# One extra edge tile per block boundary in the gather of four graph layers, and the order of work around a gated mixture of experts, on one core

## The chip, the cores and the metric

The kernel runs on one core of one Trainium2 chip. The metric is the device time of one execution in microseconds (us). Three runs of the kernel before gave 3297.33, 3298.26 and 3301.16 us; the median is 3298.26 us.

## What is computed

A node matrix x of 1250 x 512 passes four residual blocks, each behind a layer norm. E is 41250 edges, all float32.

```python
# block 1: four graph layers; src, dst are edge lists, dst sorted here
for l in range(4):
    m = relu(x[src] + (edge_attr @ We[l] + be[l]))        # one row of 512 per edge
    agg = segment_sum(m, dst, num_segments=1250)
    h = ((1 + eps[l]) * x + agg) @ W1[l] + b1[l]
    x = relu(relu(batch_norm(h) * gamma[l] + beta[l]) @ W2[l] + b2[l])
# block 2: attention, then y through a dense mixture of 8 experts
gate = softmax(y @ gate_W + gate_b)                        # [1250, 8]
hid = gelu(einsum('nd,edf->nef', y, W1) + b1)              # 512 -> 256, each expert
out = einsum('ned,ne->nd', hid @ W2 + b2, gate)
# block 3: alpha + mean over edges of beta + bias
alpha, beta = xn @ wc, xn @ wn
gamma = segment_sum(beta[dst], src) / counts[:, None]
# block 4: a small row-wise pipeline over a few columns, then the sum
```

## The kernel before

**Blocks and tiles.** The 1250 nodes are NB = 10 blocks of NP = 125. The sorted edges are cut into tiles of P = 128; T0 = 324 tiles hold them with padding, and two tiles make a group, G0 = 162 of them. The tiles of a group are summed into one PSUM bank and the bank is added to the rows of one destination block. Where a new block begins inside a group, the edges of the new block in that group are wanted a second time: so each of the nine inner block boundaries has an extra group, made of the same two tiles read again with other row numbers (`FIX` in `edge_tables`). That gives NG = 171 groups and T = 342 tiles a layer. The nine extra groups stand last.

**One layer's gather (`gine_layers`).** For each tile: POOL issues an indirect DMA that fetches 128 rows of 512 floats (L696) into one of SLOTS = 11 buffers; DVE adds the edge term and takes the maximum (L725, `tile`); ACT makes the one-hot matrix of destinations with two activations (L885, L893); PE multiplies both, two matmul instructions a tile (L962, `sums`). POOL may refill a buffer only when PE has counted `slot_free` for the tile eleven earlier. At the end of a group PE waits for its own matmuls and tells DVE, which adds the bank (L737, `add`), two groups behind its tiles (LAG = 2); there are three banks. In layer 0 the destination's weight sums are made as well: `w_sum` runs six tiles ahead on PE, and DVE reduces the result in two parts (`w_sums`). In layers 1 to 3 PE also counts pairs of (block, source): 90 cells of four pair tiles each, 30 cells a layer. A cell takes the first four of the five or six groups between two entries of `PAIR_AT`; in each of these ACT makes a 128 x 1251 step matrix and a one-hot (L870, L872, L875) and PE runs three bf16 matmuls (L1070); then DVE adds the cell's result (L745, L749), and PE may begin the next cell only after that. ACT has three step buffers. After the last group come the dense matmuls of the layer.

**The mixture (`mixture`).** PE: y (L1650), the gate's product (L1657), then it waits for the softmax, turns the gate (L1684; ACT copies it out at L1716), multiplies it with b2 (L1692; DVE adds at L1751), and then runs a loop of four turns with two experts each: six `hidden` products (L1668; ACT applies gelu, L1728) and ten `outward` products (L1676; DVE adds them with the gate's weight, L1766, three banks). DVE makes `pairs` from the pair counts ahead of the loop (L1756).

**The products behind it (`node_products`).** In a new block of code: SP loads wc, wn and the bias; POOL adds up the ten blocks of `pairs` into `edges_of`, nine instructions (L1799, L1801); DVE makes the norm (`norm_rows`: L104 statistics, L107, L109, the root on ACT, L113, L115 the normed rows); PE turns all of it (L1108, `turn_rows`) after the last normed row, DVE and ACT copying out in turn (L1119, L1827); then the products with wn and wc (L1844). DVE adds the bias (L1816) and alpha (L1820).

Each of these stages is a block of code of its own, and an engine leaves it only when all engines have ended theirs.

## Time and profile before

| | value |
|---|---|
| median of three runs | 3298.26 us |
| time of the profiled execution | 3301.52 us |
| its span, first to last instruction | 3299.6 us |
| PE busy | 2894.1 us (88%) |
| DVE busy | 2112.1 us (64%) |
| ACT busy | 1847.6 us (56%) |
| POOL busy | 1404.2 us (43%) |
| mean granted TensorE clock | 0.955 |
| read from HBM | 393.77 MB |

The shares are means over stages with different limits. A clock of 1.00 is 2.4 GHz and 0.50 is 1.2 GHz. Start times count from the first instruction. A timeline row has the start, the duration of what was merged into it, the engine and line, output and inputs, the number of instructions, and in brackets how long the engine had been idle and what released it. "issue" means that the profile shows no releaser.

### The profile page before, as it was taken

How to read it: one execution, taken by the hardware profiler on the slowest of the kernel's cores; microseconds unless marked ns; L12 is line 12 of the kernel's file. 1: busy time of each engine (PE TensorE's matmuls, PEld its weight loads, DVE VectorE, ACT ScalarE, POOL GpSimd, SP SyncE). 2: the span in 40 equal slices, each digit the busy share in tenths (PEclk: the TensorE clock that was granted, in tenths of full speed). 3: DMA queues.
4: the chain of work that ended last, by engine and by line, in shares of the span. 5: the costliest groups of instructions: out<-in, count | busy, mean ns of one | idle time of the engine just before them, and what ended most of it. 6: DMA issues, size and time to landing. Idle time of an engine off the chain costs nothing. (4 is left out here: it accounts for less than half of the span.)

```text
span 3299.6 us, 35879 instructions
## 1 busy us (share of the span) xinstructions
PE 2894.1 (88%) x8017; PEld 1240.3 (38%) x8017; DVE 2112.1 (64%) x3348; ACT 1847.6 (56%) x4926; POOL 1404.2 (43%) x1542
## 2 busy tenths in 40 slices
PE   3989887799998799999889999869999999996998
PEld 1333333233334333333333333434355554443443
DVE  7888873788985489888388898463555512225142
ACT  4666643899994799997589999423222311111001
POOL 5777760677772377775077777100111100002010
PEclk9999998999999899999999999989899979998995
DMA  6777760777772477775177777210101010000000
GB/s 200 210 210 211 210 174 23 224 207 206 210 210 79 161 205 210 210 207 166 38 241 204 211 210 208 84 45 0 29 16 21 11 65 26 25 25 29 6 22 10
DMA packets 153379, 417.41 MB, mean 127 GB/s; under 512 B 37975, under 2 KB 46634, under 8 KB 152879
## 3 DMA queue, kind: packets, MB, share of 16 engines
q0 software_dynamic: 109632, 358.78, 37.7%
q1 hardware_dynamic: 42210, 53.84, 5.2%
q10 hardware_dynamic: 1338, 2.62, 0.2%
q8 instruction: 67, 1.10, 0.1%
q14 instruction: 132, 1.08, 0.1%
HBM read 393.77 MB, written 16.75 MB: 124 GB/s over the span
## 5 line engine op out<-in xcount | busy, mean ns | idle before, releaser
L696 POOL DMA_INDIRECT gathered_rows<-node_table,src_i x1368 | 1295.3, 947 | 736.3 <-DMA node_table<-xe 305.1
L962 PE MATMUL sum_ps<-gathered_rows,one_hot_dst 128*128 128x512 f32 x2736 | 1334.4, 608 | 100.2 <-PE sum_ps L962 36.9
L725 DVE SCALAR_TENSOR_TENSOR gathered_rows<-we_ps,weight_neg,gathered_rows 128x512 f32<-128x512 f32 x1368 | 975.4, 746 | 170.7 <-DMA gathered_rows<-node_table,src_i 113.3
L962 PEld LDWEIGHTS sum_ps<-gathered_rows,one_hot_dst 128*128 128x128 f32 x2736 | 485.6, 190 | 607.2 <-issue 533.9
L870 ACT ACTIVATE hT<-iota_src_odd,pair_src_neg 128x1251 bf16<-128x1251 int16 x360 | 478.4, 1329 | 89.8 <-PE mm_ps L1070 89.3
L885 ACT ACTIVATE dst_distance<-iota_dst,dst_neg 128x128 f32<-128x128 f32 x1368 | 527.9, 386 | 0.0
L737 DVE TENSOR_TENSOR agg<-sum_ps,agg 125x512 f32 x684 | 468.3, 685 | 76.7 <-PEq L965 71.7
L893 ACT ACTIVATE one_hot_dst<-dst_distance 128x128 f32<-128x128 f32 x1368 | 406.1, 297 | 146.8 <-PE sum_ps L962 140.4
L1070 PE MATMUL mm_ps<-hT 128*128 128x417 bf16 x1080 | 250.6, 340 | 80.1 <-PE sum_ps L962 19.9
L1070 PEld LDWEIGHTS mm_ps<-hT 128*128 128x128 bf16 x1080 | 81.0, 96 | 399.2 <-issue 161.2
L1766 DVE SCALAR_TENSOR_TENSOR x_nodes<-out_ps,gate,x_nodes 125x512 f32<-125x512 f32 x80 | 60.1, 751 | 211.8 <-PE out_ps L1676 211.8
L1521 ACT ACTIVATE probT<-t_ps 125x250 f32<-125x250 f32 (+3 forms) x176 | 75.9, 431 | 180.1 <-PE t_ps L1462 179.9
L1044 PE MATMUL mm_ps<-gine_w,hT 128*125 128x512 f32 x320 | 147.7, 625 | 29.9 <-ACT hT L935 29.9
L1728 ACT ACTIVATE x_normed<-mmm_ps,moe_b_now 128x500 f32<-128x500 f32 (+1 forms) x48 | 29.2, 608 | 244.8 <-PE mmm_ps L1668 244.8
L1799 POOL TENSOR_TENSOR edges_of_source<-pair_counts 125x1251 f32<-125x1251 f32 x1 | 2.8, 2828 | 366.4 <-POOLq L1623 366.4
L875 ACT ACTIVATE hT<-hT,half 128x128 bf16<-128x128 f32 x360 | 144.5, 402 | 11.7
L1014 PE MATMUL mm_ps<-xe,gine_w 128*128 128x500 f32 (+1 forms) x384 | 141.2, 515 | 5.6 <-DVE xe L809 5.6
L749 DVE SCALAR_TENSOR_TENSOR sums_of_pairs<-mm_ps,pair_half_degree,sums_of_pairs 125x1251 f32 x90 | 137.0, 1522 | 12.9 <-DVE pair_half_degree L745 0.8
L1676 PE MATMUL out_ps<-moe_w,x_normed 128*125 128x512 f32 x320 | 139.4, 595 | 4.8 <-ACT x_normed L1728 4.8
L1668 PE MATMUL mmm_ps<-yT,moe_w 128*128 128x500 f32 (+1 forms) x384 | 139.1, 522 | 2.6 <-PE out_ps L1676 2.0
L872 ACT ACTIVATE hT<-iota_dst,pair_dst_neg 128x128 f32<-128x128 f32 x360 | 138.9, 386 | 0.0
L1424 POOL TENSOR_SCALAR_AFFINE_SELECT probT<-probT 125x125 f32<-125x125 f32 x80 | 23.6, 294 | 263.4 <-ACT probT L1521 263.0
(316 smaller groups left out, 2593.0 us busy)
## 6 DMA issues: line engine op xcount, KB each, us to landing
gathered_rows<-node_table,src_i POOLq DMA_INDIRECT x1368, 3.7
node_table<-xe SPq DMA_DIRECT2D x40, 256.0 KB, 2.0
gine_w<-in_L_gnn_W SPq DMA_DIRECT2D x8, 1024.0 KB, 14.3
moe_w<-in_L_ffn_W SPq DMA_DIRECT2D x16, 512.0 KB, 4.4
pair_sums<-sums_of_pairs SPq DMA_DIRECT2D x1, 3127.5 KB, 10.8
pair_sums_in<-pair_sums SPq DMA_DIRECT2D x1, 3127.5 KB, 12.0
q_and_peak<-qT SPq DMA_DIRECT2D x8, 312.5 KB, 3.3
k_and_one<-kT SPq DMA_DIRECT2D x8, 312.5 KB, 4.4
```

Of the source, the lines that this page charges most:

```text
L696: gp.indirect_dma_start(out=rowsb[:, s, :], out_offset=None, in_=k.node_table[:, :], in_offset=bass.IndirectOffsetOnAxis(ap=k.src_i[:, t:t ...
L725: vec.scalar_tensor_tensor(rowsb[:, s, :], we_ps[:], k.weight_neg[:, t:t + 1], rowsb[:, s, :], ALU.mult, ALU.max).then_inc(mixed, 1)
L737: vec.tensor_tensor(into, sum_ps[g % BANKS][0:NP, :], into, ALU.add).then_inc(bank_free, 1)
L870: act.activation(step[:, u % STEPS, :], iota_s[:], ACT.Sign, bias=k.pair_src_neg[:, u:u + 1]).then_inc(pair_ready, 1)
L875: act.activation(pair_hot[:, u % 4, :], pair_away[:, u % 2, :], ACT.Relu, bias=half[:], scale=-0.5).then_inc(pair_ready, 1)
L885: act.activation(away[:, t % 4, :], k.iota_dst[:], ACT.Abs, bias=k.dst_neg[:, t:t + 1]).then_inc(away_set, 1)
L893: act.activation(hot[:, s, :], away[:, (t - 1) % 4, :], ACT.Relu, bias=1.0, scale=-1.0).then_inc(hot_set, 1)
L962: pe.matmul(sum_ps[g % BANKS][:], hot[:, s, :], rowsb[:, s, :], start=(j == 0), stop=(j == TG - 1)).then_inc(slot_free, 1)
L1014: return pe.matmul(mm_ps[m][:, 0:nb * NP], w1[:, kc, m * P:(m + 1) * P], uT[:, kc, b0 * NP:(b0 + nb) * NP], start=(kc == 0), stop=(kc == K ...
L1044: mm = pe.matmul(mm_ps[b % 4][0:NP, :], hT[:, kc, b * NP:(b + 1) * NP], w2[:, kc, :], start=(kc == 0), stop=(kc == KC - 1))
L1070: mm = pe.matmul(mm_ps[1 + n][:, 0:NWC], pair_hot[:, u % 4, :], step[:, u % STEPS, n * NWC:(n + 1) * NWC], start=(j == 0), stop=(j == TPG ...
L1676: last = pe.matmul(out_ps[b % 3][0:NP, :], hidT[:, h, fc, b * NP:(b + 1) * NP], w2[:, h, fc, :], start=(fc == 0), stop=(fc == FC - 1))
```

## The change

- **Edge tiles.** An extra group has one tile instead of two. The tile in which a block begins is fetched again, and nothing else. If the block begins in the second tile of its group, the other rows of that tile still belong to the main group; so the main group's block is now the last block that has begun before its end, and the extra tile carries either the old or the new block (`f_second`, `s_floor`, `fix_in`). The padded tile at the end is dropped as well (TM = 323). T goes from 342 to 332; NG stays 171. The pair tiles are as before.
- **Order.** The extra groups no longer stand last: one follows each sixteenth main group (`group_order`). `COLUMN`, `GROUP_AT`, `FIRST` and `END` say which tile stands where. `PAIR_AT` spreads the 30 cells over NG - 4 instead of NG groups.
- **Weight sums of layer 0** are split at main group 150, with the extra groups in the first part.
- **Mixture.** The loops over experts are written out. `hidden` of expert 0 goes before the gate's transposes and b2. ACT reads b1 directly. DVE makes `pairs` after expert 0, POOL adds `edges_of` after that, still in the mixture, and DVE takes the statistics of each block behind the last expert's addition.
- **Node products.** The turns of a group of blocks begin when its blocks are normed; POOL adds the bias.

```diff
+FIX_TILES = (1, TPG)
-T = NG * TG
+TM = -(-E // P)
+NT = T0 + NB - 1
+FIX_EVERY = 16
+def group_order():
+    groups = []
+    for g in range(G0):
+        groups.append((g, [t for t in range(g * TG, (g + 1) * TG) if t < TM]))
+        r, left = divmod(g + 1, FIX_EVERY)
+        if left == 0 and r < NB:
+            groups.append((G0 + r - 1, [T0 + r - 1]))
+    return groups
+
+ORDER = group_order()
+GROUP_AT = [g for g, _ in ORDER]
+COLUMN = [t for _, tiles in ORDER for t in tiles]
+GROUP_OF = [n for n, (_, tiles) in enumerate(ORDER) for _ in tiles]
+FIRST = [GROUP_OF.index(n) for n in range(NG)]
+T = len(COLUMN)
+END = FIRST[1:] + [T]
...
 # edge_tables, vector: ahead of the tiles' tables
+                ch.step(vec.memset(group_f[:, 0, NB:NB + 1], FAR))
-                for i, n in enumerate(GROUPS):
+                for i, of, n in ((0, 0, 1), (1, 1, TPG), (2, 0, TG)):
...
+                ch.step(vec.scalar_tensor_tensor(f_second[:], f_floor[:, 2:3], -float(TG), f_floor[:, 0:1],
+                                                 ALU.mult, ALU.add))
+                ch.mark(vec.tensor_scalar(f_off[:, 0:1], f_second[:], float(NP), -float(NP), ALU.mult, ALU.add))
+                ch.mark(vec.scalar_tensor_tensor(k.fix_in[:], k.fix_in[:], f_second[0:NB - 1, :],
+                                                 k.ident[0:NB - 1, 0:NB], ALU.mult, ALU.add))
...
 # edge_tables, vector: after fix_set
+                for i, n in enumerate((1, TG)):
+                    ch.mark(vec.tensor_scalar(s_floor_i[:, i, :], start[0:1, 1:NB], 1.0 / (n * P), 0.5 / (n * P) - 0.5,
+                                              ALU.mult, ALU.add))
+                ch.wait()
+                ch.step(vec.tensor_copy(s_floor[:], s_floor_i[:]))
+                ch.step(vec.scalar_tensor_tensor(s_floor[:, 0, :], s_floor[:, 1, :], -float(TG), s_floor[:, 0, :],
+                                                 ALU.mult, ALU.add))
+                ch.step(vec.tensor_tensor(s_floor[:, 0, :], s_floor[:, 0, :], block_no[0:1, :], ALU.add))
+                ch.mark(vec.tensor_scalar(k.block_d[0:1, G0:NG], s_floor[:, 0, :], float(D), -float(D),
+                                          ALU.mult, ALU.add))
...
 # gine_layers
-    PAIR_AT = [i * NG // GPL for i in range(GPL)]
+    PAIR_AT = [i * (NG - 4) // GPL for i in range(GPL)]
+        W0 = 150
+        W_SPLIT = GROUP_AT.index(W0)
...
-                            for t in range(g * TG, (g + 1) * TG):
+                            for t in range(FIRST[g], END[g]):
                                 tile(l, t)
...
 # mixture, tensor
-                with pe.Fori(0, EXPERTS // 2) as q:
...
+                for e in range(EXPERTS):
+                    pe.wait_ge(expert_loaded[e % 2], 32 * (e // 2 + 1))
+                    for j in range(HID):
+                        hidden(e, e % 2, j)
+                    if e == 0:
+                        gate_and_b2()
+                    pe.wait_ge(hid_set, (e + 1) * HID)
+                    for b in range(NB):
+                        outward(e, e % 2, b)
+                    pe.wait_ge(out_ready, NB + (e + 1) * NB)
+                    pe.sem_inc(expert_free, 1)
...
 # mixture, vector
+                        if e == EXPERTS - 1:
+                            vec.wait_ge(added, NB * (e + 1) + b + 1)
+                            vec.bn_stats(k.stats5[:, b, :], k.x[:, b, :]).then_inc(stats_set, 1)
+                    if e == 0:
+                        vec.wait_ge(pairs_loaded, 16)
+                        for b in range(NB):
...
+            @block.gpsimd
+            def _(gp):
+                ch = Chain(gp, edges_steps)
+                gp.wait_ge(pairs_set, 2 * NB)
+                for d in range(1, NB):
+                    ch.step(gp.tensor_tensor(k.edges_of[:], k.pairs[:, 0, :] if d == 1 else k.edges_of[:],
+                                             k.pairs[:, d, :], ALU.add))
...
 # node_products, gpsimd
-                    ch = Chain(gp, pool_steps)
-                    ch.step(gp.tensor_tensor(edges_of[:], pairs[:, 0, :], pairs[:, 1, :], ALU.add))
-                    for d in range(2, NB):
-                        ch.step(gp.tensor_tensor(edges_of[:], edges_of[:], pairs[:, d, :], ALU.add))
+                    gp.wait_ge(loaded, 48)
+                    for b in range(NB):
+                        gp.wait_ge(xn_ready, b + 1)
+                        gp.tensor_tensor(k.x[:, b, :], k.x[:, b, :], bias[0:NP, :], ALU.add).then_inc(biased, 1)
...
 # node_products, tensor
-                    pe.wait_ge(steps, 3 * NB + 2)
-                    turn_rows(pe, tr_ps, k.xn, k.ident, free, ready)
+                    for n, (ci, kc) in enumerate(TURNS):
+                        b0, nb = COLS[ci]
+                        if kc == 0:
+                            pe.wait_ge(xn_ready, b0 + nb)
+                        if n >= 2:
+                            pe.wait_ge(free[n % 2], n // 2)
```

## Rows read from the trace of the kernel before

**Rows 1.** The costliest groups of the page, gathers: busy, mean ns, idle before.

```profile
L696 POOL DMA_INDIRECT gathered_rows<-node_table,src_i x1368 | 1295.3, 947 | 736.3 <-DMA node_table<-xe 305.1
```

**Rows 2.** Timeline of POOL, first and last gather of layers 0 and 1.

```profile
46.43 1.00 POOL L696 DMA_INDIRECT gathered_rows<-node_table,src_i  x1 [0.16 <-issue]
...
477.48 0.95 POOL L696 DMA_INDIRECT gathered_rows<-node_table,src_i  x1 [0.30 <-issue]
587.51 0.94 POOL L696 DMA_INDIRECT gathered_rows<-node_table,src_i  x1 [109.09 <-DMA node_table<-xe]
...
1017.69 0.95 POOL L696 DMA_INDIRECT gathered_rows<-node_table,src_i  x1 [0.30 <-issue]
```

**Rows 3.** Timeline of PE in layer 1, starts of pair cells and groups.

```profile
598.54 0.69 PE L1070 MATMUL mm_ps<-hT 128*128 128x417 bf16 x3 [0.30 <-PE sum_ps L962]
...
643.22 0.70 PE L1070 MATMUL mm_ps<-hT 128*128 128x417 bf16 x3 [0.33 <-PE sum_ps L962]
...
656.07 0.71 PE L1070 MATMUL mm_ps<-hT 128*128 128x417 bf16 x3 [0.50 <-DVE sums_of_pairs L749]
...
671.13 0.70 PE L1070 MATMUL mm_ps<-hT 128*128 128x417 bf16 x3 [0.30 <-PE sum_ps L962]
...
686.07 0.69 PE L1070 MATMUL mm_ps<-hT 128*128 128x417 bf16 x3 [0.30 <-PE sum_ps L962]
...
1026.29 1.96 PE L962 MATMUL sum_ps<-gathered_rows,one_hot_dst 128*128 128x512 f32 x4 [0.30 <-PE sum_ps L962]
```

**Rows 4.** Busy time by window, layer 1's gather: length, PE, PEld, DVE, ACT, POOL, clock, DMA.

```profile
598.54:1028.25 429.71, 387.23 (x1040) 150.16 (x1040) 383.12 (x568) 393.03 (x1022) 315.32 (x333) 1.00 0.73 211
```

**Rows 5.** Timeline of the mixture, from the gate to the second turn of its loop.

```profile
2693.67 0.99 PE L1684 MATMUL pair_ps<-identity,gate 125*8 125x125 f32 x4 [2.09 <-DVEq L1748]
...
2698.02 17.43 PE L1692 MATMUL out_ps<-moe_b,gateT 8*125 8x512 f32 x20 [0.46 <-ACT gateT L1716]
...
2715.38 19.88 PE L1668 MATMUL mmm_ps<-yT,moe_w 128*128 128x500 f32 x48
...
2735.89 9.27 PE L1676 MATMUL out_ps<-moe_w,x_normed 128*125 128x512 f32 x21 [0.64 <-ACT x_normed L1728]
...
2789.20 11.16 PE L1668 MATMUL mmm_ps<-yT,moe_w 128*128 128x500 f32 x26 [0.71 <-PE out_ps L1676]
```

**Rows 6.** PE by window in the mixture: length, busy (instructions), granted clock, DMA.

```profile
2680.00:2692.00 12.00, 11.57 (x57) 0.51 0.01 1
2698.00:2715.00 17.00, 16.98 (x20) 0.50 0.00 0
2720.00:2724.00 4.00, 4.00 (x9) 0.86 0.00 0
```

**Rows 7.** Groups of the last 740 us: the additions of the mixture and POOL's.

```profile
L1766 DVE SCALAR_TENSOR_TENSOR x_nodes<-out_ps,gate,x_nodes 125x512 f32<-125x512 f32 x80 | 60.1, 751 | 211.8 <-PE out_ps L1676 211.8
...
L1801 POOL TENSOR_TENSOR edges_of_source<-edges_of_source,pair_counts 125x1251 f32<-125x1251 f32 x8 | 21.2, 2656 | 0.6
```

**Rows 8.** Timeline between the last expert and the node products.

```profile
3001.59 0.75 DVE L1766 SCALAR_TENSOR_TENSOR x_nodes<-out_ps,gate,x_nodes 125x512 f32<-125x512 f32 x1 [0.97 <-PE out_ps L1676]
...
3002.87 6.03 DVE L104 BATCH_NORM_STATS2 stats<-x_nodes 125x6 f32<-125x512 f32 x10 [0.53 <-PEq L1623]
...
3011.26 18.40 DVE L115 TENSOR_SCALAR x_normed<-x_nodes,mv,rstd 125x512 f32<-125x512 f32 x10
...
3030.93 0.68 DVE L1119 COPY xnT<-ntr_ps 128x500 f32<-128x500 f32 x1 [1.26 <-PE ntr_ps L1108]
...
3039.21 3.67 PE L1844 MATMUL nmm_ps<-wn,xnT 128*125 128x512 f32 x8 [0.51 <-DVE xnT L1119]
```

**Rows 9.** One line's instructions: the same norm in an earlier stage, min/median/max ns.

```profile
L115 DVE TENSOR_SCALAR hx<-x_normed,mv,rstd x10: 539/542/546, 2188.1 to 2220.6; 125x512 f32<-125x512 f32 x10
```

**Rows 10.** Timeline of the end of the edge tables, DVE and ACT.

```profile
43.65 0.18 DVE L555 TENSOR_TENSOR group_in_block<-from_on 128x20 f32<-128x20 f32 x1
...
44.40 0.23 ACT L395 ACTIVATE pair_dst_neg<-fix_ps 128x36 f32<-128x36 f32 x1
```

More of the change, by code:

```diff
@@ L282, in _ @@
                 ch.step(gp.memset(k.fix_in[:], 0.0))
[L283 to L284 removed]
+                for at, of in ((0, -1.0), (1, 1.0)):
+                    ch.step(gp.affine_select(out=k.fix_in[:], in_=k.fix_in[:], compare_op=ALU.not_equal, fill=of,
+                                             base=at, pattern=[[-1, NB]], channel_multiplier=1))
                 gp.sem_inc(consts, 100 - ch.done)
@@ L793, in layer @@
                                     pair_at = pair_block_at(p + PAIR_AT.index(g - LAG - 3))
-                        if first and g == G0 - AHEAD // TG - 1 + LAG:
+                        if first and g == W_BEFORE - 1 + LAG:
                             w_sums(0)
@@ L956, in sums @@
                     pe.wait_ge(bank_free, l * NG + g + 1)
-                    for j in range(TG):
-                        t = g * TG + j
+                    for t in range(FIRST[g], END[g]):
                         s = t % SLOTS
@@ L1617, in mixture @@
         hid_ready, hid_set, out_ready, added = S("hid_ready"), S("hid_set"), S("out_ready"), S("added")
-        centred, b1_set = S("centred"), S("b1_set")
+        centred, stats_set, edges_steps = S("centred"), S("stats5_set"), S("edges_of_steps")
         pairs_loaded, pairs_set = S("pairs_loaded"), S("pairs_set")
-        ITEMS = [("hidden", j) for j in range(HID)] + [("out", b) for b in range(NB)]
         with nc.Block() as block:
@@ L1678, in outward @@
                     last.then_inc(out_ready, 1)
-                pe.wait_ge(gate_set, 1)
-                for b in range(NB):
-                    if b >= 4:
-                        pe.wait_ge(gateT_set, b // 4)
-                    last = pe.transpose(tr_ps[(b // 4) % 2][0:EXPERTS, (b % 4) * NP:(b % 4 + 1) * NP],
-                                        gate[:, b, :], k.ident[0:NP, 0:NP])
-                    if b % 4 == 3 or b == NB - 1:
-                        last.then_inc(gate_turned, 1)
@@ new lines, in _ @@
+                for e in range(EXPERTS):
+                    pe.wait_ge(expert_loaded[e % 2], 32 * (e // 2 + 1))
[8 more added lines that the diff above has]
+                    pe.sem_inc(expert_free, 1)
@@ L1811, in _ @@
                     ch = Chain(vec, steps)
-                    norm_rows(vec, ch, root_ready, root_done, k.x, k.xn, stats, mv, rstd, 1)
+                    for b in range(NB):
+                        ch.mark(vec.bn_aggr(mv[:, b, :], k.stats5[:, b, :]))
+                    ch.wait()
+                    ch.step(vec.tensor_scalar(rstd[:], mv[:, :, 1], LN_EPS, None, ALU.add))
+                    vec.sem_inc(root_ready, 1)
+                    vec.wait_ge(root_done, 1)
+                    ch.step(vec.reciprocal(rstd[:], rstd[:]))
+                    for b in range(NB):
+                        vec.tensor_scalar(k.xn[:, b, :], k.x[:, b, :], mv[:, b, 0:1], rstd[:, b:b + 1],
+                                          ALU.subtract, ALU.mult).then_inc(xn_ready, 1)
                     turned_out(vec, vec.tensor_copy, 0, tr_ps, xnT, free, ready)
-                    vec.wait_ge(loaded, 48)
                     for b in range(NB):
-                        ch.mark(vec.tensor_tensor(k.x[:, b, :], k.x[:, b, :], bias[0:NP, :], ALU.add))
-                    ch.wait()
-                    for b in range(NB):
+                        vec.wait_ge(biased, b + 1)
                         vec.wait_ge(alpha_ready, b + 1)
```

215 lines of the change are left out of this document (102 added, 113 removed).

## The prediction

> **What bounds the kernel now.** I read the page's groups first, then the timelines of POOL and PE in the gather, then the windows, and last the timelines around the mixture.
>
> The gather fills four stretches of some 430 us. A gather costs POOL 0.95 us and 0.30 us of issue, 1.25 us in all [rows 1, 2]. Layer 0 takes 431.05 us from the first gather to the 342nd, 1.264 us a step; layer 1 takes 430.18 us, 1.262 us a step [rows 2]. So POOL hardly stops, and 341 steps of 1.25 us would be 426 us. That makes POOL look like the only bound. The reader should look at PE too. In layer 1 a pair cell of five groups takes PE 12.85 us (643.22 to 656.07, and its end waited 0.50 us for DVE's addition), one of six groups 14.94 us (671.13 to 686.07) [rows 3]. POOL needs 2.50 us a group, 12.5 and 15.0 us. PE is thus slower than POOL in a five-group cell and even with it in a six-group cell. Today's 30 cells are nine of five and 21 of six groups: 9 x 12.85 + 21 x 14.94 = 429.4 us. The trace has 429.7 us from the first count to the last group's end (598.54 to 1028.25) [rows 3]. Layers 1 to 3 are bound by PE and POOL at once. In the same stretch DVE is busy 383, ACT 393 and POOL 315 us of 430 [rows 4]; the gaps in PE's 387 us are waits for its own last matmul, once a group, and none of them goes away.
>
> **Gather of layer 0.** It has no pair counting, and POOL's pace sets it. Ten gathers of 342 go: 10 x 1.25 = **-12.5 us**. The number of groups stays, so PE and DVE lose less than POOL. I keep 10 to 13.
>
> **Gather of layers 1 to 3.** POOL would win 12.5 us here also, from 426 to 414 us. PE wins ten tiles of two matmuls; a matmul of this size costs 0.44 us in a dense row (9.27 us for 21) [rows 5], so 10 x 0.88 = 8.8 us. Against that, with NG - 4 in `PAIR_AT` 13 cells have five groups, 16 six, and the last has ten to itself: four more cells of 12.85 instead of 14.94 us, and four more plain groups at the end of about 2.1 us (14.94 - 12.85), plus what the waiting cells lose, some 0.5 us together. PE's total goes from 429.4 to about 421 us, above POOL's 414. A single-tile group is always one that also has a pair tile; it comes early in its cell, where ACT has step buffers in hand, and I cost it at nothing (its cover gone, ACT is late by at most the tile's matmuls that no longer cover it, 0.88 us for each of 27, 24 us). I take 8 us a layer, **-24 us**. From below 5 us a layer, if the hand-over from DVE is exposed in more cells; from above 12.5.
>
> **Edge tables.** DVE has about three small instructions more ahead of the tiles' tables and six after `fix_set`, each like the 0.18 us row with a wait behind it. DVE ends at 43.83 and ACT at 44.63 us [rows 10], so 0.8 us of the later ones is hidden. **+1 us**; 0 to 2.
>
> **Start of the mixture.** The gate's product ends at 2691.58 (2693.67 less 2.09 of waiting), the turns take to 2698.02, b2 17.4 us, `hidden` of expert 0 starts at 2715.38, and `outward` runs from 2735.89 to about 2753.3: 61.7 us [rows 5]. After the change `hidden` starts at 2691.58 and takes the same 20 us, since the clock is at 0.5 there now as it is at 2715.38 [rows 6]. The softmax, 2.1 us, disappears under it. The turns need 3.5 us (4.35 now, at half clock). Then b2. What is its clock? It fell to 0.50 while the gate's narrow products kept PE 96% busy, stayed at 0.50 through all of b2 although PE was 100% busy, and rose only some five microseconds into `hidden` [rows 6]. So b2, with eight rows, does not raise it, and the low work before it (turns, waits) lets it fall. I take 17.4 us again, and then 2.7 us more for the first part of `outward`, which now meets half clock, and 0.8 us because `outward` waits for the last b2 addition: 20 + 3.5 + 17.4 + 0.8 + 20.1 = 61.8 us. **0 us**. Most of this part of the change is given back.
> The Trainium skill (TensorE: Matmul & The Clock Gate, "What's actually happening") says that the gate follows how busy PE has been and that activity releases it. By that rule b2, back to back behind `hidden`, would run at full clock. This case's trace disagrees in the one place where it can: 17 us of gapless b2 at 0.50 [rows 6]. The rule's outcome is the second rival below.
>
> **Loop written out.** The turn of the loop costs 0.71 us of PE idle at 2789.20 [rows 5]; part of that is the wait for the last product, which stays. Three turns: **-1.5 us**; 0 to -2.1. ACT's copies of b1 lie under PE.
>
> **POOL's `edges_of` in the mixture.** 24 us of additions (2.66 us each, [rows 7]) go beside one expert's ten `outward` additions. These take 0.75 us of about 1.7 us a block [rows 7, 8]. DVE's `pairs` work moves under `hidden` of expert 1. Nearest rows: statistics beside POOL's additions take 0.60 us [rows 8], the normed rows beside them 1.84 instead of 0.54 us [rows 8, 9]. The addition reads PSUM and one operand in SBUF, like the statistics; I take **0**. Stretched as the normed rows are, 2.6 us against 1.7, it would cost ten times 0.9, 9 us.
>
> **Statistics by block and the norm.** From the last addition's end (3002.34) to the first product (3039.21) it is 36.9 us [rows 8]. Now: the last block's statistics 0.7, leaving the stage 0.5, aggregation, root and reciprocal about 1.9 (2.4 now from 3008.9 to 3011.26, part of it slowed beside POOL). Ten normed rows at 0.54 us without POOL [rows 9], overlapping, 4.9. POOL's bias additions wait for the three loads and so come later. DVE copies the turned blocks only after its ten rows, so nearly all of the turning stands behind them, as now: 3030.93 to 3039.21, 8.3 us [rows 8]. Sum 16.3 us, **-20.6 us**. The six microseconds of bias additions that leave DVE were hidden under the products. If the rows stay slow beside POOL (1.84 us), only 8 us are won; with half of that, 15. Above, 22.
>
> **Sum.** -12.5 - 24 + 1 + 0 - 1.5 + 0 - 20.6 = -57.6 us. The profiled execution took 3301.5 us (span 3299.6), 3.3 us more than the median of 3298.3. So 3243.9 us for a like execution, and **3240.7 us** as a median.
>
> **Rivals.**
> 1. POOL alone paces layers 1 to 3. For it: the 0.30 us gaps never grow in rows 2. Against it: the cell lengths [rows 3]. It gives 12.5 us a layer: 3227 us.
> 2. The clock stays up through b2 (the page's rule). b2 then takes 8.7 us and `outward` starts at full clock: 8.7 + 2.7 = 11.4 us less: 3229 us. Against it: rows 6.
> 3. Overlap costs: POOL's additions stretch `outward`, or single-tile groups make ACT late. 9 us or up to 24: 3250 to 3265 us.
> 4. The extra groups are paid by the group (a wait of PE, a bank, an addition), not by the tile. Then the gather wins next to nothing: 3277 us. Against it: POOL steps per tile [rows 2].
> 5. Slower than before: the hand-over of a cell from DVE to PE goes bare. It is the addition of a bank, the copy and the pair addition, some 2.4 us, hidden under the next group's matmuls; with the 0.5 us seen in a five-group cell now [rows 3] it is nearly covered. Uncovered in all 90 cells it costs 216 us and gives 3457 us; from 0.64 us a cell (58 us) on it decides. I see no reason for it in six-group cells.
>
> **How the numbers follow.** Forecast 0.62, rival 1 0.09, rival 2 0.11, rival 3 0.14, rival 4 0.02, rival 5 0.01, both 1 and 2 0.01. The range takes in rivals 1 and 2 and the lower half of 3: 3225 to 3256 us. 0.2% of this kernel is 6.6 us, about what a measurement can tell. Only rival 5 is slower, and no case lies within 0.2% but an unseen loss: faster 0.97, same 0.02, slower 0.01.
>
> **What would show it.** Layer 0: first to last gather 418.5 us (331 steps). Layer 1: 420 to 422 us from the first count to the end of the last group, and gathers that wait longer than 0.30 us for PE. The clock at 0.5 through b2 and into expert 0's `outward`. Additions L1766 still at 0.75 us beside POOL. Normed rows at 0.5 us, and the first product with wn 16 us after the mixture's last addition. The prediction is wrong if PE's cells shorten by more than their tiles, if b2 runs at full clock, or if POOL's loads let its additions meet the normed rows.

## The result: 3239.9 us, 1.8% faster

The changed kernel takes 3239.87 us (median of four runs, 3234.17 to 3242.53), the kernel before beside it 3298.66 us. The ratio is 0.9819, 95% interval 0.9802 to 0.9836. The forecast was 3240.7 us. The profiled execution took 3241.73 us, its span is 3239.6 us; that of before was 3301.52 and 3299.6 us. The two spans differ by 60.0 us, and nine stretches between marks that both traces have add up to it:

| stretch | before | after | difference |
| --- | --- | --- | --- |
| start to first gather | 46.43 | 46.78 | +0.35 |
| first gather of layer 0 to that of layer 1 | 541.08 | 529.49 | -11.59 |
| layer 1 to 2 | 528.76 | 520.06 | -8.70 |
| layer 2 to 3 | 529.68 | 521.18 | -8.50 |
| first gather of layer 3 to the gate's product | 1031.30 | 1029.00 | -2.30 |
| gate's product to `hidden` of expert 1 | 76.22 | 72.49 | -3.73 |
| from there to the end of the last `outward` | 247.89 | 246.01 | -1.88 |
| from there to the first product with wn | 37.85 | 17.36 | -20.49 |
| first product with wn to the end | 260.39 | 257.23 | -3.16 |

**The gather.** The page's group of gathers, and POOL's timeline at the first and last gather of layers 0 and 1, answer to [rows 1, 2].

```profile
L742 POOL DMA_INDIRECT gathered_rows<-node_table,src_i x1328 | 1257.4, 947 | 736.5 <-DMA node_table<-xe 303.9
```

```profile
46.78 0.99 POOL L742 DMA_INDIRECT gathered_rows<-node_table,src_i  x1 [0.16 <-issue]
...
466.14 0.95 POOL L742 DMA_INDIRECT gathered_rows<-node_table,src_i  x1 [0.30 <-issue]
576.27 0.94 POOL L742 DMA_INDIRECT gathered_rows<-node_table,src_i  x1 [109.17 <-DMA node_table<-xe]
...
998.76 0.95 POOL L742 DMA_INDIRECT gathered_rows<-node_table,src_i  x1 [0.30 <-issue]
```

A gather still costs 947 ns, and there are 40 fewer. Layer 0 now takes 419.36 us from first to last (431.05 before), layer 1 422.49 (430.18). The two layers were even; now the one with pair counting is 3.1 us longer. POOL's waits beyond the 0.30 us of issue grew from 3.4 to 8.3 us in layer 1, and hardly in layer 0 (4.3 to 5.1). Something other than POOL has its say in layer 1. PE's timeline there, the starts of cells as in [rows 3]:

```profile
644.53 0.69 PE L1118 MATMUL mm_ps<-hT 128*128 128x417 bf16 x3 [0.30 <-PE sum_ps L1009]
...
657.38 0.71 PE L1118 MATMUL mm_ps<-hT 128*128 128x417 bf16 x3 [0.51 <-DVE sums_of_pairs L796]
...
670.04 1.10 PE L1009 MATMUL sum_ps<-gathered_rows,one_hot_dst 128*128 128x512 f32 x2 [0.30 <-PE sum_ps L1009]
671.44 0.70 PE L1118 MATMUL mm_ps<-hT 128*128 128x417 bf16 x3 [0.30 <-PE sum_ps L1009]
...
684.61 0.71 PE L1118 MATMUL mm_ps<-hT 128*128 128x417 bf16 x3 [0.82 <-DVE sums_of_pairs L796]
...
1008.22 1.10 PE L1009 MATMUL sum_ps<-gathered_rows,one_hot_dst 128*128 128x512 f32 x2 [0.30 <-PE sum_ps L1009]
```

A five-group cell still takes 12.85 us (644.53 to 657.38). PE runs a group's sums ahead of its count, so the stretch from 657.38 to 671.44 holds the sums of the next cell's first group, here a single-tile group, the row with only x2. The stretch takes 14.06 us where one with full groups took 14.94: 0.88 us less, the tile's two matmuls. The next one (671.44 to 684.61) has five groups and takes 13.17, since its end waited 0.82 us for DVE's pair addition in place of the usual 0.5. The window over the whole stretch, as [rows 4]:

```profile
587.25:1009.30 422.05, 378.70 (x1020) 146.22 (x1020) 377.21 (x559) 387.86 (x1002) 305.81 (x323) 1.00 0.72 208
```

It is 422.05 us long, 7.7 us less than in [rows 4], and PE's busy time fell by 8.5.

**The mixture.** The timeline of PE, as [rows 5], and the windows, as [rows 6] but with all engines (length, PE, PEld, DVE, ACT, POOL, granted clock, DMA):

```profile
2646.51 14.90 PE L1686 MATMUL pair_ps<-gate_w,yT 128*125 128x8 f32 x80 [0.47 <-ACT yT L1743]
2661.26 19.30 PE L1697 MATMUL mmm_ps<-yT,moe_w 128*128 128x500 f32 x48
2680.40 0.59 PE L1715 MATMUL pair_ps<-identity,gate 125*8 125x125 f32 x4
...
2683.75 14.93 PE L1723 MATMUL out_ps<-moe_b,gateT 8*125 8x512 f32 x20 [0.46 <-ACT gateT L1758]
2699.55 19.30 PE L1705 MATMUL out_ps<-moe_w,x_normed 128*125 128x512 f32 x40 [0.87 <-DVE x_nodes L1781]
2719.00 17.02 PE L1697 MATMUL mmm_ps<-yT,moe_w 128*128 128x500 f32 x48
```

```profile
2664.00:2684.00 20.00, 18.21 (x57) 9.60 (x56) 0.00 (x0) 6.42 (x10) 0.00 (x0) 0.95 0.00 0
2684.00:2700.00 16.00, 15.13 (x21) 5.68 (x21) 6.87 (x10) 0.00 (x0) 0.00 (x0) 0.57 0.00 0
2700.00:2704.00 4.00, 4.00 (x6) 1.54 (x6) 0.66 (x1) 0.00 (x0) 0.00 (x0) 0.58 0.02 4
2704.00:2719.00 15.00, 14.85 (x35) 6.23 (x34) 6.21 (x10) 0.00 (x0) 0.00 (x0) 1.00 0.00 0
```

The clock is at the upper level when b2 begins. A mean of 0.57 over 16 us means some 2.2 us at 1.00 and the rest at 0.50, so it fell at about 2686; it stays low until some four microseconds into `outward`. b2 takes 14.93 us in place of 17.43, and `outward` 19.30 us.

**Behind the mixture.** The timelines of DVE, POOL and PE, as [rows 8]:

```profile
2965.06 0.75 DVE L1787 SCALAR_TENSOR_TENSOR x_nodes<-out_ps,gate,x_nodes 125x512 f32<-125x512 f32 x1 [0.24 <-PE out_ps L1705]
2965.84 0.69 DVE L1791 BATCH_NORM_STATS2 stats<-x_nodes 125x6 f32<-125x512 f32 x1
2967.07 0.77 DVE L1850 BATCH_NORM_AGGREGATE mv<-stats 125x2 f32<-125x6 f32 x10 [0.53 <-PEq L1656]
...
2968.82 4.66 DVE L1857 TENSOR_SCALAR x_normed<-x_nodes,mv,rstd 125x512 f32<-125x512 f32 x10
2973.39 0.68 DVE L1154 COPY xnT<-ntr_ps 128x500 f32<-128x500 f32 x1
...
2975.99 12.30 POOL L1838 TENSOR_TENSOR x_nodes<-x_nodes,gnn_bias 125x512 f32<-125x512 f32 x10 [217.54 <-DMA gnn_bias<-in_L_gnn_bias]
...
2982.37 3.67 PE L1895 MATMUL nmm_ps<-wn,xnT 128*125 128x512 f32 x8 [0.52 <-issue]
```

The ten normed rows take 4.66 us in place of 18.40, and the last block's statistics end 0.7 us after the last addition (2965.81 to 2966.53). POOL's bias additions begin 2.5 us after the last row, when their load has landed. That load turns out to matter (below).

### The profile page after: what moved, and what is told of

Read it like the earlier page. It is cut to its first block and busy times, and to the rows that moved or that the text cites. A ratio compares the mean times of both kernels' runs of the same rounds, so it can differ in the third digit from the quotient of the medians.

```text
span 3239.6 us, 35006 instructions
## 1 busy us (share of the span) xinstructions
PE 2861.2 (88%) x7927; PEld 1224.0 (38%) x7927; DVE 2066.7 (64%) x3308; ACT 1814.5 (56%) x4821; POOL 1377.9 (43%) x1512
## 5 line engine op out<-in xcount | busy, mean ns | idle before, releaser
L742 POOL DMA_INDIRECT gathered_rows<-node_table,src_i x1328 | 1257.4, 947 | 736.5 <-DMA node_table<-xe 303.9
L1009 PE MATMUL sum_ps<-gathered_rows,one_hot_dst 128*128 128x512 f32 x2656 | 1299.4, 607 | 94.6 <-DVE gathered_rows L771 35.8
L771 DVE SCALAR_TENSOR_TENSOR gathered_rows<-we_ps,weight_neg,gathered_rows 128x512 f32<-128x512 f32 x1328 | 947.7, 746 | 162.6 <-DMA gathered_rows<-node_table,src_i 101.8
L1009 PEld LDWEIGHTS sum_ps<-gathered_rows,one_hot_dst 128*128 128x128 f32 x2656 | 468.7, 190 | 585.3 <-issue 510.5
L932 ACT ACTIVATE dst_distance<-iota_dst,dst_neg 128x128 f32<-128x128 f32 x1328 | 512.7, 386 | 0.0
L941 ACT ACTIVATE one_hot_dst<-dst_distance 128x128 f32<-128x128 f32 x1328 | 394.4, 297 | 141.1 <-PE sum_ps L1009 135.4
L1753 ACT ACTIVATE x_normed<-mmm_ps,moe_b 128x500 f32<-128x500 f32 (+1 forms) x48 | 29.2, 609 | 247.2 <-PE mmm_ps L1697 247.2
L922 ACT ACTIVATE hT<-hT,half 128x128 bf16<-128x128 f32 x360 | 144.5, 402 | 11.7
L1497 PE MATMUL t_ps<-q_and_peak,k_and_one 128*125 128x250 f32 (+7 forms) x352 | 127.5, 444 | 6.5 <-ACT q_and_peak L1543 6.5
```

The lines of the kernel that those rows point to most:

```text
L742: gp.indirect_dma_start(out=rowsb[:, s, :], out_offset=None, in_=k.node_table[:, :], in_offset=bass.IndirectOffsetOnAxis(ap=k.src_i[:, COL ...
L771: vec.scalar_tensor_tensor(rowsb[:, s, :], we_ps[:], k.weight_neg[:, COLUMN[t]:COLUMN[t] + 1], rowsb[:, s, :], ALU.mult, ALU.max).then_inc ...
L922: act.activation(pair_hot[:, u % 4, :], pair_away[:, u % 2, :], ACT.Relu, bias=half[:], scale=-0.5).then_inc(pair_ready, 1)
L932: act.activation(away[:, t % 4, :], k.iota_dst[:], ACT.Abs, bias=k.dst_neg[:, COLUMN[t]:COLUMN[t] + 1]).then_inc(away_set, 1)
L941: act.activation(hot[:, s, :], away[:, (t - 1) % 4, :], ACT.Relu, bias=1.0, scale=-1.0).then_inc(hot_set, 1)
L1009: pe.matmul(sum_ps[g % BANKS][:], hot[:, s, :], rowsb[:, s, :], start=(t == FIRST[g]), stop=(t + 1 == END[g])).then_inc(slot_free, 1)
```

## The experiments

Twelve kernels, in three sets, each beside its own runs of the kernel before. The medians of those are 3299.25 us (`gather_alone`, `late_alone`, `b2_first`, `edges_back`), 3301.26 us (`two_before`, `two_after`, `extras_shifted`, `b2_between`) and 3302.50 us (the other four), against 3298.66 us beside the changed kernel. The ratios, with their 95% intervals, are to these. A difference from the changed kernel's 3239.87 us crosses sets and is uncertain by the 1 to 4 us between them. Where a stretch of the table above is named, it is read from that run's trace.

### The two halves of the change

`gather_alone` has the tables and the gather of the changed kernel (`edge_tables`, `gine_layers`, 332 tiles in the order of `group_order`) and the mixture and node products of the one before (`mixture`, `node_products`); `late_alone` is the reverse.

> The new edge tables and gather, with the mixture and the node products as in the kernel before. Theory (ten tiles fewer, layers 1 to 3 set by PE and POOL together): layer 0 shorter by 11.5 to 12.5 us, layers 1 to 3 by 8 to 9 us each, the tables longer by 0.4 us, so about -37 us up to the end of the fourth gather, a ratio of 0.989; less by up to 6 us if the attention again sees a lower clock. Rival, POOL alone paces all four layers: -49 us, 0.985. Rival, groups are paid rather than tiles: under -10 us.

> The gather as in the kernel before, with the new mixture and node products. Theory: -3.7 us at the start of the mixture, -1.9 us over the seven other experts, -20.5 us from the last outward product to the first product with wn, and nothing up to the gate's product: -26 us, a ratio of 0.992. The 3.2 us that the end won beside the forecast come again if they belong to this part (the bias on POOL): -29 us; if they are the clock's, they may stay away.

`gather_alone` took 3264.76 us against 3299.25 (ratio 0.9881, 0.9863 to 0.9899), `late_alone` 3271.43 (0.9909, 0.9892 to 0.9925). By the medians that is -34.5 and -27.8 us, together -62 where the whole gave -58.8. The halves add up within their intervals, which are some 12 and 11 us wide. The gather's half excludes both rivals: 49 us, which POOL alone would give, lies outside its interval, and so do 10 us. In the late half the stretches repeat: expert 1 begins 74.21 us after the gate's product began (72.49 in the changed kernel), the seven experts take 246.01, and 16.54 us lead to the first product with wn.

### What sets layers 1 to 3

`two_before` (from the kernel before) and `two_after` (from the changed one) leave out the middle one of the three counting matmuls of every pair tile, so the middle third of the counts is missing from the output. No other engine's work changes.

```diff
-                    for n in range(3):
+                    for n in (0, 2):
                         mm = pe.matmul(mm_ps[1 + n][:, 0:NWC], pair_hot[:, u % 4, :],
```

> The kernel before, with two of the three counting matmuls of every pair tile (the middle third of the counts is left out, and what hangs on it in the output). It takes some 0.23 us of PE per pair tile, about 0.9 us a cell, and touches neither POOL nor ACT nor DVE. Theory (in layers 1 to 3 PE and POOL are even at 430 us): POOL still needs its 430 us, so the gathers stay at 430 us and the time within 5 us of 3299. Rival, PE alone set these layers before: up to -27 us a layer.

> The changed kernel with the same third of the counting left out. Theory (after the change PE is the slower by a little): layers 1 to 3 fall from 422.1 us to POOL's pace, as layer 0 shows it: 331 steps, 418.5 to 419.5 us, so -8 to -11 us in all, 3230 us, and POOL's waits over 0.30 us shrink from 8 to about 4 us a layer. Rival, ACT (388 of 422 us busy) or a fixed cost of the 171 groups holds the layers at 422: no change, 3240 us.

`two_before` took 3281.62 us (0.9937, 0.9920 to 0.9954), 20 us less than the kernel beside it, and more than the 5 us expected. Its gathers took 426.8, 427.1 and 427.4 us. In layer 1 no step waited beyond its issue:

```profile
588.28 0.94 POOL L696 DMA_INDIRECT gathered_rows<-node_table,src_i  x1 [110.55 <-DMA node_table<-xe]
...
1015.12 0.95 POOL L696 DMA_INDIRECT gathered_rows<-node_table,src_i  x1 [0.30 <-issue]
```

So POOL's bare pace for 342 gathers is 426.84 us, 1.252 us a step (414.3 us for the 331 steps of the changed kernel), and PE added 3.3 us to it already before the change. `two_after` took 3215.59 us (0.9740, 0.9723 to 0.9756), 24 us less than the changed kernel and more than twice the 8 to 11 us expected. Its gathers took 416.36, 418.29 and 418.65 us, still 2 to 4 us above the bare pace. The window of layer 1's gather:

```profile
576.00:993.00 417.00, 360.14 (x892) 135.44 (x893) 370.92 (x553) 393.70 (x1021) 313.93 (x332) 0.97 0.74 215
```

ACT is as busy as ever (394 us) and the groups are as many, and still the layer went below 422. So neither ACT nor a cost by the group held it at 422 us; PE did. From one layer's first gather to the next, the change is worth 11.6 and 10.8 us with the lighter PE (523.04 to 511.49, 523.01 to 512.25) and 8.7 and 8.5 us with the full one. The matmuls cost more than the gathers show: PE still has groups to sum when the last gather is issued, and the layer's dense part waits for that: between the two lie 11.7 us in the changed kernel (998.76 to 1010.44).

`direct` takes off PE what it only waits for. DVE waits for the group's last matmul itself.

```diff
-                    pe.wait_ge(slot_free, l * T + END[g])
-                    pe.sem_inc(group_summed, 1)
...
-                    vec.wait_ge(group_summed, l * NG + g + 1)
+                    vec.wait_ge(slot_free, l * T + END[g])
```

> The changed kernel, where DVE waits for the group's last matmul itself (slot_free) and PE no longer waits for it and then signals it: 0.30 us of PE, 171 times a layer, go. Theory (after the change a cell is PE's matmuls plus these waits): PE drops out as a bound, layers 1 to 3 fall from 422.1 to 416 to 418.5 us of gathers as with a third of the counting left out, and PE's backlog at their end shrinks; layer 0 stays. -12 to -20 us, 3220 to 3228 us. Rival, the hand-over from DVE takes the wait's place: -3 us or less.

3205.00 us (0.9706, 0.9690 to 0.9722), 35 us less than the changed kernel and 15 better than the best that was expected. Within a cell of layer 1, PE's timeline shows counts and sums without a gap, 2.26 us a group (627.30 to 629.56) in place of 2.56 (644.53 to 647.09 of the changed kernel):

```profile
627.30 0.71 PE L1116 MATMUL mm_ps<-hT 128*128 128x417 bf16 x3 [2.51 <-DVE sums_of_pairs L796]
627.85 1.88 PE L1009 MATMUL sum_ps<-gathered_rows,one_hot_dst 128*128 128x512 f32 x4
629.56 0.70 PE L1116 MATMUL mm_ps<-hT 128*128 128x417 bf16 x3
630.10 1.88 PE L1009 MATMUL sum_ps<-gathered_rows,one_hot_dst 128*128 128x512 f32 x4
```

The gathers take 416.11, 415.94 and 418.53 us. From layer to layer it is 511.15 and 509.13 us, 8.9 and 12.1 us less than in the changed kernel. The expectation held the gathers right and PE's backlog too small: the first transpose of the dense part now comes 8.4 us after the last gather (991.11 to 999.50), not 11.7. The spans of the two traces differ by 35.9 us: 1.3 in layer 0, 8.9 and 12.1 in layers 1 and 2, and 13.6 from the fourth layer's first gather to the gate's product, a stretch that varies between traces (see layer 3 in the next section). The rival was half right in its place: PE now waits 2.0 to 3.7 us for DVE's pair addition at 13 of the 30 cell starts of layer 1, and the gathers still come within 1.6 to 4.3 us of POOL's bare pace. The granted clock is lower, 0.94 in that window (575 to 991) where it was 1.00, and the layer is shorter all the same.

`extras_shifted` puts each of the nine single-tile groups four main groups later.

```diff
+FIX_SHIFT = 4
...
-        r, left = divmod(g + 1, FIX_EVERY)
-        if left == 0 and r < NB:
+        r, left = divmod(g + 1 - FIX_SHIFT, FIX_EVERY)
+        if left == 0 and 0 < r < NB:
```

> The changed kernel with the nine single-tile groups four main groups later, so that none of them carries a pair tile (now each is the first group of a cell, and its count waits for DVE's pair addition of the cell ahead, 0.82 us in place of 0.5). Theory (PE's matmuls set the cell, wherever the single tile sits): layers 1 to 3 stay within 1 us of 422.1; the bare hand-over gives back 0.3 us nine times, at most 3 us a layer, so 3231 to 3240 us. Rival, ACT becomes late behind single-tile groups that carry a pair tile (0.88 us of cover each, nine a layer): 4 to 8 us a layer won, down to 3218 us.

The edit does less than the text above says. `PAIR_AT` and the group order give the places: in the changed kernel three of the nine are the first group of a cell, three the second and three the third. In `extras_shifted` five lie behind the cell's four pair tiles, but three are the first group of a cell and one the second, and these four still carry a pair tile.

3247.06 us (0.9833, 0.9817 to 0.9850), 7 us more than the changed kernel (5 with each beside its own runs of the kernel before), outside both expectations, though the two intervals overlap. ACT's lateness found no support: five groups in place of none are without a pair tile, and nothing was won. The cells have the same lengths, 12.85, 14.05 and 14.91 us. PE's waits for DVE at the 30 cell starts of layer 1 sum to 10.8 us; they were 9.1 in the changed kernel and 6.6 before it. From the first cell's start to the last one's it is 403.0 us in place of 401.4, and the gathers of all three layers take 424.0 to 424.8 us in place of 422.1 to 422.5. In the seven traces with the changed kernel's gather, 17 of the 21 layers take 421.8 to 422.7 us and four 423.8 to 425.2, so one layer alone would not tell.

The cell starts show where. DVE's pair addition runs while PE sums the last groups of a cell and the first of the next. Where a five-group cell is ahead and one of these groups has a single tile, the wait grows to 1.33 to 1.68 us. In the changed kernel that is so once in layer 1, in `extras_shifted` three times. The changed kernel, then `extras_shifted`:

```profile
627.16 1.10 PE L1009 MATMUL sum_ps<-gathered_rows,one_hot_dst 128*128 128x512 f32 x2 [0.30 <-ACT one_hot_dst L941]
629.61 0.71 PE L1118 MATMUL mm_ps<-hT 128*128 128x417 bf16 x3 [1.36 <-DVE sums_of_pairs L796]
```

```profile
683.06 0.71 PE L1119 MATMUL mm_ps<-hT 128*128 128x417 bf16 x3 [1.68 <-DVE sums_of_pairs L797]
...
725.79 0.71 PE L1119 MATMUL mm_ps<-hT 128*128 128x417 bf16 x3 [1.34 <-DVE sums_of_pairs L797]
...
850.37 0.71 PE L1119 MATMUL mm_ps<-hT 128*128 128x417 bf16 x3 [1.33 <-DVE sums_of_pairs L797]
```

Layers 2 and 3 have such waits at the same cells.

### b2 and the clock

> The changed kernel with the gate's transposes and b2 ahead of the first expert again. Theory of the forecast (time is only moved): 0 us, 3240 us. By the trace after the change, where the gate's product start to expert 1's start took 72.5 us in place of 76.2: +3.7 us, 3244 us. b2 takes 17.4 us, all of it at half clock, and the first expert's hidden products begin at half clock. Rival, b2 behind full-clock products runs much faster there: +9 us or more.

```diff
+                gate_and_b2()
                 for e in range(EXPERTS):
                     pe.wait_ge(expert_loaded[e % 2], 32 * (e // 2 + 1))
                     for j in range(HID):
                         hidden(e, e % 2, j)
-                    if e == 0:
-                        gate_and_b2()
```

ACT's copies of the turned gate move with them.

3239.63 us (0.9813, 0.9797 to 0.9830): no difference from the changed kernel's median. Its trace shows expert 1 beginning 76.13 us after the gate's product and b2 back at half clock:

```profile
2668.11 17.42 PE L1723 MATMUL out_ps<-moe_b,gateT 8*125 8x512 f32 x20 [0.46 <-ACT gateT L1748]
```

```profile
2668.00:2685.00 17.00, 16.89 (x20) 6.34 (x20) 6.19 (x9) 0.05 (x1) 0.00 (x0) 0.50 0.00 0
```

Over all traces of this study the old order takes 74.6 to 76.2 us there (four traces) and the new one 70.9 to 74.2 (eight). The order is worth about 3 us, too little for the medians to tell. Of the expectation, b2 at 17.4 us and at half clock came true; the 3.7 us show in the trace (76.13 less 72.49) and not in the median.

`b2_between` puts each of b2's products behind an `outward` product of expert 0. Each of the two has its own bank, and DVE adds them in that order.

```diff
-                        gate_and_b2()
+                        gate_turns()
                     pe.wait_ge(hid_set, (e + 1) * HID)
                     for b in range(NB):
                         outward(e, e % 2, b)
+                        if e == 0:
+                            b2_product(b)
...
```

> The changed kernel, where each of b2's ten products follows an outward product of the first expert instead of all ten ahead of them. Theory (b2's eight-row products alone let the clock fall; between full ones it stays up, once it has risen): b2 and outward together take 26 to 30 us in place of 35.1, so -5 to -9 us, 3233 us, and the first expert's stretch shows a clock near 1.0. Rival, any low-row product among the others holds the clock at 0.5: b2 and outward take 35 to 52 us, 0 to +17 us. Rival, DVE's two additions a block (1.5 us) set the pace: still under 26 us.

3235.60 us (0.9798, 0.9782 to 0.9815), 4.3 us below the changed kernel, by itself not to be told from it (the intervals overlap). The trace tells: expert 1 begins 64.73 us after the gate's product, 7.8 us earlier, and b2 and `outward` take 29.7 us (2677.43 to 2707.15). Timeline and window of PE:

```profile
2680.29 1.98 PE L1705 MATMUL out_ps<-moe_w,x_normed 128*125 128x512 f32 x4
2682.20 1.12 PE L1726 MATMUL out_ps<-moe_b,gateT 8*125 8x512 f32 x2
2683.25 1.98 PE L1705 MATMUL out_ps<-moe_w,x_normed 128*125 128x512 f32 x4
```

```profile
2676.00:2707.00 31.00, 30.33 (x66) 9.88 (x66) 13.71 (x19) 0.95 (x2) 0.00 (x0) 1.00 0.00 1
```

With the same ten products between full ones the clock stays at the upper level, here and in `direct_between`; a period of product and b2 is 2.96 us, and DVE's two additions, 1.44 us, fit into it. The second rival is excluded, the first too.

### The norm, POOL and the load

> The changed kernel with POOL's nine additions of edges_of back in the node products, ahead of its bias additions; statistics by block and the bias on POOL stay. Theory (POOL's additions slow DVE's normed rows from 0.5 to 1.84 us each): the ten rows take 18 us in place of 4.7, +13 us, 3253 us; expert 1's outward additions stay at 0.75 us. Rival, the gain at this place came from the statistics moved and the engines' order alone: +2 us or less. Rival, the bias additions, now some 26 us later, are waited for by PE: +20 us or more.

```diff
+                    ch = Chain(gp, edges_steps)
+                    for d in range(1, NB):
+                        ch.step(gp.tensor_tensor(edges_of[:], pairs[:, 0, :] if d == 1 else edges_of[:],
+                                                 pairs[:, d, :], ALU.add))
                     gp.wait_ge(loaded, 48)
```

The same nine additions go from the mixture.

3260.81 us (0.9883, 0.9862 to 0.9903), 21 us more than the changed kernel where 13 were expected. The stretch to the first product with wn took 38.80 us in place of 17.36. DVE's and POOL's timelines:

```profile
2964.59 24.42 DVE L1853 TENSOR_SCALAR x_normed<-x_nodes,mv,rstd 125x512 f32<-125x512 f32 x10
...
2964.06 21.88 POOL L1829 TENSOR_TENSOR edges_of_source<-edges_of_source,pair_counts 125x1251 f32<-125x1251 f32 x8
```

The mean of 2.44 us a row mixes two kinds, and so did the 1.84 of [rows 8]. Row by row, the eight that meet `edges_of` take 2.14 to 3.05 us here, one to each addition of 2.40 to 2.89 us; the last two meet the bias additions and take 1.48. Before the change six rows took 2.56 to 3.10 us, and the last four, behind POOL's last addition, 0.53: there the statistics ran beside POOL's first additions, and fewer rows met the others. The line of this run:

```profile
L1853 DVE TENSOR_SCALAR x_normed<-x_nodes,mv,rstd x10: 1478/2620/3052, 2964.6 to 2987.5; 125x512 f32<-125x512 f32 x10
```

The stretch is 1 us longer than before the change: the statistics moved up alone win nothing. The last rival of the expectation names +20 us or more, which fits the time, but its cause is excluded: from the first product with wn to the end it takes 257.4 us, as in the changed kernel (257.2), so PE does not wait for the bias. The Trainium skill (SBUF — State Buffer, "SBUF: two separate sides") says that POOL and some DVE instructions take a shared pair of ports in turn, one fully blocking the other. The trace agrees: one row passes per POOL addition, and the additions with an operand in PSUM, which run beside the same POOL work in expert 1 of the changed kernel, stay at 0.75 us.

> The changed kernel with the ten statistics in one row behind the mixture again. Theory: they took 6.03 us there and 0.7 us of them stays behind the last addition now, so +5.3 us from the last outward product to the first product with wn (17.4 to 22.7 us), nothing elsewhere. Rival: interleaved they stretched the last expert, which gives 2 us or more back: under +3.5 us in all.

```diff
-                        if e == EXPERTS - 1:
-                            vec.wait_ge(added, NB * (e + 1) + b + 1)
-                            vec.bn_stats(k.stats5[:, b, :], k.x[:, b, :]).then_inc(stats_set, 1)
...
 # node_products
+                    for b in range(NB):
+                        ch.mark(vec.bn_stats(k.stats5[:, b, :], k.x[:, b, :]))
+                    ch.wait()
```

One run, 3247.14 us. The stretch took 28.60 us, 11.2 more, not 5.3. The rows are slow again, because they now meet the bias additions, whose load has landed:

```profile
2957.52 6.03 DVE L1846 BATCH_NORM_STATS2 stats<-x_nodes 125x6 f32<-125x512 f32 x10 [0.53 <-PEq L1656]
...
2965.15 11.29 DVE L1856 TENSOR_SCALAR x_normed<-x_nodes,mv,rstd 125x512 f32<-125x512 f32 x10
...
2966.47 13.54 POOL L1834 TENSOR_TENSOR x_nodes<-x_nodes,gnn_bias 125x512 f32<-125x512 f32 x10 [216.82 <-DMA gnn_bias<-in_L_gnn_bias]
```

Three rows take 0.54 us, and from the start of POOL's additions on each takes 1.48. 5.3 us for the statistics and 6.6 for the rows (11.29 less 4.66) make 11.9, near the 11.2. The changed kernel's fast rows rest on a load that lands late.

> The changed kernel with the ten bias additions on DVE again, behind its copies of the turned blocks. Theory of the forecast: they are hidden under the products either way, first product with wn to the end 257 us, 0 us. Rival: the 3.2 us by which this stretch fell from 260.4 us come from them, and it goes back to 260 us.

```diff
-                        gp.tensor_tensor(k.x[:, b, :], k.x[:, b, :], bias[0:NP, :], ALU.add).then_inc(biased, 1)
...
+                    for b in range(NB):
+                        vec.tensor_tensor(k.x[:, b, :], k.x[:, b, :], bias[0:NP, :], ALU.add).then_inc(biased, 1)
```

One run, 3233.03 us, 1.1 us below the lowest run of the changed kernel (3234.17). The last stretch took 258.80 us, between the two answers. It takes 255.6 to 260.4 us over all traces, with the old code (260.39 in `gather_alone`, 255.91 in `two_before`) and with the new (260.31 in `stats_back`, 255.65 in `late_alone`). The time goes with the granted clock of the stretch: 255.6 to 257.5 us at 0.86 to 0.87 (nine traces), 258.8 to 260.4 us at 0.85 (five). So the last 3.2 us of the table are the clock's in that trace and belong to no part of the change that these runs show; a gain or loss by moving the bias did not show. With the bias on DVE nothing can meet the rows.

### The two improvements together

> That and b2's products between the first expert's outward ones, which won 7.8 us from the gate's product to the second expert. The two lie in different stages, so the gains should add: 3212 to 3220 us. Rival: the clock in the mixture depends on what comes before, and the gain of the second is lost or halved, 3220 us or more.

3202.80 us (0.9693, 0.9676 to 0.9709), beside 3205.00 for `direct` alone. That is below the 3212 to 3220 us expected, because `direct` alone had won more than expected. In the trace the stretch from the gate's product to expert 1 is 64.73 us against 70.88, so 6.2 us of the 7.8 are there; the intervals of the two versions overlap widely, and the addition of the gains is not shown by the times. It has the lowest median of the study, 37 us below the changed kernel.

## Why the prediction was right, step by step

- **Gather of layer 0**, -12.5: -11.7 in the gathers, as forecast within its 10 to 13.
- **Layers 1 to 3**, -8 each: 8.7 and 8.5 from layer to layer. The stretch from the first count to the last group was forecast as 420 to 422 us and took 422.05. The step "PE and POOL at once" was right: relief of PE by either of two means brings the gathers to 1.6 to 4.3 us above POOL's bare pace, and with PE's full work rival 1 (12.5 us) fails. What was off is the weight: POOL's bare pace is 426.8 us for 342 gathers, so PE cost 3.3 us of 430.2 already before. Not every gap of PE was a wait for its own last matmul, as the working has it, and the single-tile groups were not free: the waits for DVE at the cell starts of layer 1 went from 6.6 to 9.1 us. ACT's lateness, rival 3's second half, did not appear.
- **Layer 3.** Of its 8 us the trace shows only 2.3 up to the gate's product. The gathers won as forecast (430.97 to 422.08 us, 8.9 less), but from the last gather to the gate's product the changed kernel took 606.9 us and the kernel before 600.3, a stretch that the change leaves all but untouched. The windows say why (`before`, the changed kernel, `stats_back`):

```profile
2077.00:2677.00 600.00, 540.90 (x1737) 272.44 (x1737) 290.32 (x535) 173.58 (x386) 51.81 (x114) 0.95 0.11 32
```

```profile
2039.00:2646.00 607.00, 547.97 (x1733) 274.13 (x1731) 292.44 (x538) 170.83 (x373) 52.19 (x115) 0.94 0.11 32
```

```profile
2041.00:2637.00 596.00, 535.89 (x1733) 269.87 (x1731) 292.14 (x538) 170.53 (x373) 52.16 (x115) 0.96 0.11 33
```

  Over the ten traces with PE's full work in the gather, this stretch takes 596.1 and 596.2 us at a granted clock of 0.96, 599.4 to 600.4 at 0.95 (five) and 604.5 to 606.9 at 0.94 (three), with the old gather or the new. So the 6 us are the clock's. From the fourth layer's first gather on, the eight with the new gather take 1018.2 to 1029.0 us (mean 1023.4) and the two with the old one 1031.3 and 1030.0; the profiled execution is the slow end. Why the clock differs from run to run is open.
- **Edge tables**, +1: +0.35.
- **Start of the mixture**, 0: -3.7 in the profiled execution, about -3 over all traces. b2 ran at half clock for the most part, as forecast, but the clock fell only 2.5 us into it, so b2 took 14.9 and not 17.4 us, and `hidden` and `outward` took 19.3 us each where 20 and 20.1 were forecast. When the clock falls differs from run to run: in `edges_back` and `late_alone`, which have the same order, it fell 0.1 us before b2's first product, b2 took 17.4 us as forecast, and the stretch 74.2 us. So the turns and waits ahead of b2 can bring the clock down by themselves, and what b2's products did shows in that it stayed down under them. Rival 2 (b2 at 8.7 us, all at the upper clock) failed. The Trainium skill (TensorE: Matmul & The Clock Gate, "What's actually happening") has activity release the gate. The trace agrees for full products and disagrees for b2 alone, PE 99% busy at 0.50 in `b2_first`; with full ones between, the same products run at 1.00.
- **Loop written out**, -1.5: -1.9.
- **POOL's additions beside expert 1's**, 0: the additions of line 1787 stayed at 751 ns.
- **Statistics and norm**, -20.6 (16.3 us left): -20.5 from the last `outward` product. From the last addition's end, the forecast's own mark, 16.6 us are left (2965.81 to 2982.37), 20.3 less than before. The size was right, the reason incomplete. Rows at 0.5 us need POOL silent, and the text took as given that its loads come late enough. They did by 2.5 us, which is luck: in `stats_back` POOL began 1.3 us after the first row where it begins 7.2 us after it here, and the rows took 6.6 us more. The price of rows beside POOL was too low: 1.84 us is the mean of six slow rows and four fast ones, and beside POOL throughout the change would have won nothing at this place (`edges_back`), not 8 us.

The sum of -57.6 us met -60.0 of the spans and -58.8 of the medians. The errors are small and of both signs: layer 3's missing 6 us against 3.7 at the mixture and 3.2 at the end. That the sum came within 1 us of the median is in part luck, since the 6 and the 3.2 us are the clock's in one trace.

## What to carry to other kernels

Where two engines are even, compare the length of the repeating cell on each, not the busy shares: the gain is about what the slower one loses (8.5 to 8.7 us a layer here, not 12.5), and an engine's wait for its own last instruction is part of its cell. Let the consumer wait for the producer's own counter instead of having the producer wait and then signal; here that was worth 35 us, more than half of the whole change. Before work is moved to POOL, ask which DVE instructions it will meet and what keeps them apart, and make that a wait of the program rather than the luck of a load.

## What the runs showed of the hardware

- Narrow products alone didn't bring the clock up: eight rows deep and back to back they ran at 0.50 for 17 us with PE 100% busy [rows 6]; alternating with products of 128 rows they ran at 1.00 for 31 us (`b2_between`).
- A normed row (TENSOR_SCALAR from SBUF to SBUF) takes 0.54 us alone, 2.14 to 3.05 us beside POOL's additions of 2.40 to 2.89 us and 1.48 us beside its bias additions of 1.25 to 1.45 us, one row to an addition, while a SCALAR_TENSOR_TENSOR that reads PSUM takes 0.75 us either way.
- The same code varies by 11 us (1018.2 to 1029.0) from the fourth gather's start to the gate, and the last stretch by 4.7 us (255.6 to 260.3), both with the granted clock (0.96 to 0.94, and 0.87 to 0.85). One trace is not enough to price an edit of 3 us.
